# Attention over 64 pairs of heads, the pair's products on two column halves of one bank

**Profiler page.** How to read it: one execution, slowest core, us unless ns; L and a number is a source line. 1 busy time by engine, 2 the same in 40 slices (tenths; PEclk the granted TensorE clock), 3 DMA queues, 4 the chain that set the end, 5 groups by cost and what they waited for, 6 DMA issues and landing times. The chain is left out here.

```text
span 1397.8 us, 27895 instructions
## 1 busy us (share of the span) xinstructions
PE 1198.9 (86%) x7969; PEld 958.6 (69%) x7969; DVE 988.1 (71%) x2755; ACT 830.2 (59%) x2266; POOL 759.6 (54%) x949
## 2 busy tenths in 40 slices
PE   4888379997399999999999999999999995399991
PEld 3788369997276666677667767767677773399991
DVE  5998557776276687787777777777777773477873
ACT  3665334443266777777777777777777773244440
POOL 2266724444065555675775765765766755244443
PEclk9998589999599999999999999999999997699996
DMA  9991122221356655566665566655556650122216
GB/s 280 364 123 52 44 52 61 60 62 31 85 127 151 136 129 126 130 161 136 137 144 127 138 151 136 145 135 129 139 135 140 148 132 20 41 63 59 61 51 185
DMA packets 122657, 165.15 MB, mean 118 GB/s; under 512 B 40164, under 2 KB 84079, under 8 KB 122512
## 3 DMA queue, kind: packets, MB, share of 16 engines
q1 hardware_dynamic: 109648, 144.34, 44.1%
q0 software_dynamic: 8640, 16.93, 4.0%
q10 hardware_dynamic: 4224, 2.10, 0.5%
HBM read 26.59 MB, written 36.96 MB: 45 GB/s over the span
## 5 line engine op out<-in xcount | busy, mean ns | idle before, releaser
L1551 POOL TENSOR_TENSOR b_probs<-b_probs,b_recip 128x128 f32<-128x128 f32 (+3 forms) x512 | 352.1, 717 | 282.5 <-DVE b_recip L1775 282.5
L489 ACT ACTIVATE b_probs<-b_s_bank,b_neg_max 128x256 f32<-128x256 f32 (+3 forms) x512 | 267.3, 534 | 62.1 <-DVE b_neg_max L481 62.0
L1391 POOL DMA_INDIRECT y_rows<-f_y_sb,f_dest x142 | 139.2, 980 | 190.8 <-DVE f_y_sb L1364 185.6
L1599 PE MATMUL b_s_bank<-b_stack 128*128 128x256 f32 (+3 forms) x1024 | 216.4, 343 | 19.5 <-DMA b_stack<-b_qk 10.5
L481 DVE TENSOR_REDUCE b_neg_max<-b_s_bank 128x1 f32<-128x256 f32 (+3 forms) x512 | 214.3, 477 | 15.4 <-PE b_s_bank L473 13.6
L416 PE MATMUL b_ring<-ident,b_probs 128*128 128x128 f32 x1280 | 180.7, 283 | 25.9 <-DVE b_qk L351 25.2
L416 PEld LDWEIGHTS b_ring<-ident,b_probs 128*128 128x128 f32 x1280 | 137.1, 142 | 64.0 <-issue 28.0
L509 PE MATMUL b_pv_bank<-b_pt,b_v 128*64 128x512 f32 (+3 forms) x1024 | 166.1, 445 | 8.6 <-DVE b_y L1784 5.8
L1599 PEld LDWEIGHTS b_s_bank<-b_stack 128*128 128x128 f32 x1024 | 139.7, 192 | 43.1 <-ACT b_probs L489 22.4
L1334 ACT ACTIVATE f_hid_hi<-f_hid_bank 128x384 fp32r<-128x384 f32 x142 | 69.8, 492 | 157.2 <-PE f_hid_bank L1287 157.2
L509 PEld LDWEIGHTS b_pv_bank<-b_pt,b_v 128*64 128x64 f32 x1024 | 90.8, 136 | 92.5 <-issue 68.7
(11 more groups left out here) (305 smaller groups left out, 2846.5 us busy)
## 6 DMA issues: line engine op xcount, KB each, us to landing
b_stack<-b_qk SPq DMA_DIRECT2D x128, 384.0 KB, 4.9
b_stack<-b_qk SPq DMA_DIRECT2D x128, 256.0 KB, 4.9
x_sorted<-a_blank SPq DMA_DIRECT2D x64, 260.0 KB, 5.4
b_stack<-b_qk SPq DMA_DIRECT2D x128, 128.0 KB, 4.9
f_xs<-x_sorted SPq DMA_DIRECT2D x142, 65.0 KB, 1.9
b_yc<-y_rows SPq DMA_DIRECT2D x16, 256.0 KB, 4.2
f_yc<-y_rows SPq DMA_DIRECT2D x16, 256.0 KB, 5.2
y_rows<-f_y_sb,f_dest POOLq DMA_INDIRECT x142
```

Of the source, the lines that this page charges most:

```text
L489: nc.scalar.activation(probs[:, P_AT[i]:P_AT[i] + (i + 1) * P], s_tile(sc, i), ACT.Exp, bias=sc.neg_max[:, i:i + 1], accum_out=sums[:, i:i ...
L1391: nc.gpsimd.indirect_dma_start(out=g.y_rows, out_offset=bass.IndirectOffsetOnAxis(dest[:, i:i + 1], 0), in_=y_sb[i % NY][:], in_offset=Non ...
L1551: nc.gpsimd.tensor_tensor(part, part, recip[:, i:i + 1].to_broadcast([P, (i + 1) * P]), ALU.mult).then_inc(probs_done, 1)
L1599: nc.tensor.matmul(s_tile(sc, i), stack[u % 2][:, 0, i * P:i * P + P], stack[u % 2][:, part, 0:(i + 1) * P], start=(i == S_GROUPS[group][0 ...
```

**Starting point.**

| what | value |
|---|---|
| measured, median of 3 | 1401.85 us |
| profiled execution: its own time / span | 1399.56 us / 1397.8 us |
| score matmuls of the long attention, first and last start | 374.4 and 1158.1 us |
| busy over the span: PE, DVE, ACT, POOL | 1198.9, 988.1, 830.2, 759.6 us |
| mask matmuls of three even heads in a row start at | 600.97, 612.32, 624.26 us |
| granted TensorE clock from 500 to 1150 us | 1.00 |
| stack copies, issue to landing, 600 to 660 us: min/median/max | 4.1/4.9/5.6 us |

**Reference program.**

```python
# x: 8 sequences x 512 tokens x 128
def attn_b(x, Q, K, V, W):          # 16 heads, 64 wide
    q = einsum('qdh,bcd->bhcq', Q, x) * sq
    k = einsum('qdh,bcd->bhcq', K, x) * sq
    v = einsum('vdh,bcd->bhcv', V, x) * sv
    att = einsum('bhcq,bhCq->bhcC', q, k) / 64
    p = softmax(where(causal, att, -inf))
    y = einsum('bhcC,bhCv->bhcv', p, v)
    return einsum('dvh,bhcv->bcd', W, y) * c
x = x + attn_a(layernorm(x), ...)
x = x + ffn(layernorm(x), ...)
x = x + attn_b(layernorm(x), Q, K, V, W)
x = x + ffn(layernorm(x), ...)
```

**Patch.** The loop now runs over pairs of heads, and the engines' orders are rewritten around it. The product of both heads of a pair runs at once, the even head on one column half and the odd head on the other, so that the bank holds the pair's output as it stands: the copies and the addition that formed `y` are gone, and the low part is taken by VectorE instead of GpSimd. There are two `pt` buffers. Each pair's v is one ring entry, projected a step ahead. q and k are projected apart, with the transposes of the pair before in between. The odd head's masks stand behind its predecessor's last transposes. Its transposes are copied out by VectorE, ScalarE, ScalarE; the even head's by ScalarE, VectorE, VectorE, as before. The routing's work is assigned to steps of a pair. The diff, cut to its core:

```diff
-TURN_BY = ("act", "dve", "dve")
+TURN_BY = (("act", "dve", "dve"), ("dve", "act", "act"))
...
-PV_SIDES = ((0, 0), (1, 1), (2, 1), (3, 0))
-def head_pv_sides(nc, pv_bank, v_at, pt, full):
-    for j, side in PV_SIDES:
-        nth = nc.tensor.matmul(pv_bank[side * KD:side * KD + KD, j * P:T], v_at(j), pt[:, PT_AT[j]:PT_AT[j] + T - j * P],
-                               start=j < 2, stop=j > 1)
...
+def pair_pv(nc, pv_bank, v_at, pt, full):
+    for j in range(QT):
+        for side in range(2):
+            nth = nc.tensor.matmul(pv_bank[side * KD:side * KD + KD, j * P:T], v_at(side, j),
+                                   pt[side][:, PT_AT[j]:PT_AT[j] + T - j * P], start=j == 0, stop=j == QT - 1)
...
-                p = pair_behind(u, 3)
-                if p is not None:
-                    pool.wait_ge(y_hi_done, p + 1)
-                    nc.gpsimd.tensor_tensor(y_parts[1][:], y[:], y_parts[0][:].bitcast(F32),
-                                            ALU.subtract).then_inc(y_lo_done, 1)
...
         @block.tensor
...
+            for n in steps:
+                even, odd = 2 * n, 2 * n + 1
+                if paired(n):
+                    scores(even)
+                    masks(even)
+                if paired(n - 1):
+                    turned(even - 2, (0, 1, 2))
+                if paired(n + 1):
+                    project("q", n + 1)
+                if coming(n, TURNED) is not None:
+                    turn(coming(n, TURNED))
...
+                if paired(n - 2):
+                    output(n - 2)
+                if paired(n - 1):
+                    turned(odd - 2, (0,))
+                if paired(n + 1):
+                    project("k", n + 1)
...
+                if paired(n):
+                    scores(odd)
+                if paired(n - 1):
+                    turned(odd - 2, (1, 2))
+                if paired(n):
+                    masks(odd)
...
+                if paired(n + 1):
+                    values(n + 1)
+                if paired(n - 1):
+                    products(n - 1)
...
         @block.scalar
...
+            for n in steps:
+                if paired(n):
+                    exponentials(even, 0)
+                    exponentials(even, 1)
+                if paired(n + 1):
+                    part_hi("q", n + 1, q[0])
+                if coming(n, TURNED) is not None:
+                    xn_turned(coming(n, TURNED))
...
+                if paired(n):
+                    exponentials(even, 2)
+                if paired(n + 1):
+                    part_hi("k", n + 1, k[0])
...
+                if paired(n - 1):
+                    turned(odd - 2, 1)
+                    turned(odd - 2, 2)
+                if paired(n):
+                    exponentials(odd, 0)
+                    exponentials(odd, 1)
+                    exponentials(odd, 2)
...
+                    act.wait_ge(pv_full, 2 * n)
+                    wait(act, z_full, n - 1)
+                    nc.scalar.activation(y_parts[0][:], pv_bank[:], ACT.Copy).then_inc(y_hi_done, 1)
+                if paired(n + 1):
+                    split_hi(nc, act, rg, ("v", n + 1), v_half(n + 1))
...
+                if paired(n):
+                    turned(even, 0)
...
-                    nc.scalar.activation(y[row:row + KD, P:T], pv_bank[KD:P, P:T], ACT.Copy).then_inc(low_done, 1)
...
         @block.vector
...
+            for n in steps:
+                if paired(n):
+                    head_max(nc, dve, sc, even, 0)
+                    head_max(nc, dve, sc, even, 1)
+                if paired(n - 1):
+                    turned(even - 2, 1)
+                    turned(even - 2, 2)
+                if paired(n):
+                    head_max(nc, dve, sc, even, 2)
+                if paired(n + 1):
+                    part_lo("q", n + 1, q)
...
+                if paired(n - 1):
+                    turned(odd - 2, 0)
+                if paired(n + 1):
+                    part_lo("k", n + 1, k)
...
+                if paired(n):
+                    reciprocals(even)
+                    head_max(nc, dve, sc, odd, 0)
+                    head_max(nc, dve, sc, odd, 1)
+                    head_max(nc, dve, sc, odd, 2)
+                    reciprocals(odd)
...
+                if paired(n - 1):
+                    dve.wait_ge(y_hi_done, n)
+                    nc.vector.tensor_tensor(y_parts[1][:], pv_bank[:], y_parts[0][:].bitcast(F32),
+                                            ALU.subtract).then_inc(y_lo_done, 1)
...
-                    nc.vector.tensor_copy(y[row:row + KD, 0:P], pv_bank[0:KD, 0:P]).then_inc(y_done, 1)
-                    nc.vector.tensor_tensor(y[row:row + KD, P:T], pv_bank[0:KD, P:T], y[row:row + KD, P:T],
-                                            ALU.add).then_inc(y_done, 1)
```

More of the change, by code:

```diff
@@ L316, in split_by @@
     return ("act",) if key[0] in HI_ONLY else ("dve",) if key[0] in LO_ONLY else ("act", "dve")
-TURN_BY = ("act", "dve", "dve")
+TURN_BY = (("act", "dve", "dve"), ("dve", "act", "act"))
 def long_split_by(key):
     if key[0] == "turn":
-        return (TURN_BY[key[2]],)
+        return (TURN_BY[key[1] % 2][key[2]],)
     return ("act",) if key[0] == "v" else split_by(key)
@@ L500, in head_pv @@
     return last
-PV_SIDES = ((0, 0), (1, 1), (2, 1), (3, 0))
-def head_pv_sides(nc, pv_bank, v_at, pt, full):
-    for j, side in PV_SIDES:
-        nth = nc.tensor.matmul(pv_bank[side * KD:side * KD + KD, j * P:T], v_at(j), pt[:, PT_AT[j]:PT_AT[j] + T - j * P],
-                               start=j < 2, stop=j > 1)
-        if j > 1:
-            nth.then_inc(full, 1)
+def pair_pv(nc, pv_bank, v_at, pt, full):
[3 more added lines that the diff above has]
+                                   pt[side][:, PT_AT[j]:PT_AT[j] + T - j * P], start=j == 0, stop=j == QT - 1)
+            if j == QT - 1:
+                nth.then_inc(full, 1)
 class Plan:
@@ L1411, in attention_b @@
     NU = NB * NH
[L1412 to L1416, removed]
+    NPAIR = NU // 2
+    SUMMED, ADDED, SEEN, NORMED, TURNED = 0, 1, 1, 2, 3
+    Z_OUT, MEANT, APPLIED, ROWS, SCORED, COUNTED, SENT = 1, 2, 3, 4, 5, 6, 14
+    steps = range(-1, NPAIR + NP)
     turns = lambda u: [("turn", u, k) for k in range(len(PT_BANKS))]
-    def paired(u):
-        return u // 2 + 1 if u % 2 == 0 and 0 <= u + 2 < NU else None
@@ L1423, in coming, with paired @@
[L1423 to L1433, removed]
-    order = [("xn", 0)]
[L1436 to L1447, removed]
+    def paired(p):
+        return 0 <= p < NPAIR
@@ new lines, in coming, with leaving @@
+    def coming(n, h):
+        return n // NP + 1 if n % NP == h and 0 <= n // NP < NB - 1 else None
+    def leaving(n, h):
+        return n // NP - 1 if n % NP == h and 0 < n // NP <= NB else None
+    order = [("xn", 0)]
+    for n in steps:
+        even, odd = 2 * n, 2 * n + 1
+        if paired(n - 1):
+            order += turns(even - 2)
+        if paired(n + 1):
+            order.append(("q", n + 1))
+        if coming(n, TURNED) is not None:
+            order.append(("xn", coming(n, TURNED)))
+        if leaving(n, ROWS) is not None:
+            order.append(("rows", leaving(n, ROWS)))
+        if paired(n - 1):
+            order.append(turns(odd - 2)[0])
+        if paired(n + 1):
+            order.append(("k", n + 1))
+        if leaving(n, SCORED) is not None:
+            order.append(("scores", leaving(n, SCORED)))
+        if paired(n - 1):
+            order += turns(odd - 2)[1:]
+        if leaving(n, COUNTED) is not None:
+            order.append(("counts", leaving(n, COUNTED)))
+        if paired(n + 1):
+            order.append(("v", n + 1))
@@ L1456, in attention_b @@
         rt = Route(nc, ctx, "b_r", 1, pl, z)
-        n = Moments(nc, ctx, "b_n")
+        n_ = Moments(nc, ctx, "b_n")
         pv_bank = pb("pv_bank")
@@ L1463, in attention_b @@
         probs = [sb(f"probs{i}", [P, NPT], F32) for i in range(2)]
-        pt = sb("pt", [P, NPT], F32)
+        pt = [sb(f"pt{i}", [P, NPT], F32) for i in range(2)]
         sums = sb("sums", [P, QT], F32)
@@ L1467, in attention_b @@
         v = sb("v", [P, 2 * VW], F32)
-        y = sb("y", [P, T], F32)
         y_parts = (sb("y_hi", [P, T], F32R), sb("y_lo", [P, T], F32R))
@@ L1479, in attention_b @@
         pv_full = sem("pv_full")
-        low_done = sem("low_done")
-        y_done = sem("y_done")
         y_hi_done = sem("y_hi_done")
@@ L1492, in xn_at, with v_half @@
             return [part[:, b % 2 * T + cols.start:b % 2 * T + cols.stop] for part in (xn_hi, xn_lo)]
-        def v_parts(u):
-            quarter, i = u // VQ, u % VQ
-            return v[:, quarter % 2 * VW + i * VW // 2:quarter % 2 * VW + (i + 1) * VW // 2]
+        def v_half(p):
+            return v[:, p // 2 % 2 * VW + p % 2 * VW // 2:p // 2 % 2 * VW + (p % 2 + 1) * VW // 2]
         @block.sync
@@ L1534, in summed @@
                 nc.gpsimd.tensor_tensor(yc[0][:], yc[0][:], yc[1][:], ALU.add).then_inc(yc_summed, 1)
```

(244 more changed lines are left out.)

44 lines of the change are left out of this document (removed).

**Forecast.** A loop through the stack's DMA was to bound the pair: 12.9 us against 12.25, 42 us more over 64 pairs. Input copies added 5, the tail returned about as much, the DMA some more: 1436 us, range 1365 to 1470.

**After the run.** The kernel now needs 7.7% more time.

The change made the kernel slower: 1509.13 us (median of 4 runs, 1506.76 to 1517.13) against 1402.03 us in the same session. The ratio is 1.0775, 95% interval 1.075 to 1.0799, so 107.1 us more.

The account below looks back on a forecast made before the run.

Parts of the forecast that it names:

- a loop: Long attention: even head's masks through k's split and the stack's DMA to the next even scores set the pair, 12.9 us.
- The failed step: Long attention's pair: the loop sums to 12.9 us against 12.25, so 0.65 x 64 = 42 us more.
- that idle time: TensorE before the next even scores: its own order reaches them some 1.7 us before the stack lands, and it idles.
- The sequence's work in the loop: ScalarE's copy of the next sequence's input, in the loop's chain: about 0.6 us a sequence, 5 us.
- The work up to the end of k's low part: From the even masks: ScalarE's chain 4.7 us plus k's low part 0.64, so the DMA starts 5.4 us after them.
- From k's low part to the next scores: Stack's DMA, from the end of k's low part to the scores it releases: taken as 6.1 us.
- scores to masks: End of the loop, from the next even head's scores up to their masks: 1.4 us.
- a DMA that meets less traffic: The stack's DMA: meeting less traffic, it gives back some more time; no size stated.
- The tail: Behind the last head, no y to add and no GpSimd subtraction: gives back about as much as the input copy's 5 us.
- The product: TensorE, per pair: two products of 1.30 us become one of about 2.4, saving 0.2 us.
- The other side: DMA lands in 4.5 to 5 us or ScalarE overlaps better; TensorE stays the limit, 1348 us; chance of faster 0.28.

**Why the forecast had the direction and missed the size.**

The kernel took 1509.13 us; 1436 was forecast, with a range that ended at 1470.

**The main cause was named, and the runs show it.** The forecast was that the pair would be set no longer by TensorE's work but by a loop: the even head's masks, the work up to k's low part, the stack's DMA, the next even head's scores. The changed kernel's k is projected so late that TensorE runs out of work and waits 1.9 us per pair, on average, for the stack copy made from it. With k's projection and its split (and so k's entry in the ring) moved directly behind q's, and nothing else, the changed kernel took 1415.7 us, so 93.4 of the 107.1 us were the place of k. With the stack filled from the previous pair's q and k, which gives other scores and frees the DMA from the newest split, it took 1350.72 us, and TensorE's wait before the even scores was gone. With the odd masks back ahead of the transposes it took 1508.45 us, so their place is not the cause. The Trainium skill gives the rule that was broken, in "DMA: Bandwidth & Descriptors", section "Rules for kernel authors": "Issue the DMA early, do compute, wait on its semaphore late". This case agrees: each copy takes as long in both kernels (4.9 to 5.0 us from issue to landing), but k's low part, which releases it, ended 4.38 us after the even masks before and 6.52 after.

**The failed step: the mean pair was priced as a plain one, at 12.9 us.** Plain pairs, those without work for another sequence in the loop and at full clock, took about 13.0 us; the mean was 14.03. The forecast added 0.65 us to each pair's 12.25, or 42 us. The plain loop's own length is worth (13.0 - 12.3) x 64 = 45 us. The other 62 us were missed, in two terms:

- *The clock, about 23 us, not in the sum at all.* The forecast said that TensorE idles before the even scores, and took that idle time as the whole price. Behind such a wait of 2.14 us the granted clock was 0.59 for 4 us, ten transposes took 2.14 us instead of 1.26, and the way from the masks to k's low part grew from 5.92 to 7.02 us in the next round (716.35 to 723.37). That was the first of a sequence's eight steps, one for each pair of heads; with the clock kept up as told below, the way took 5.91 us on average in this step. These transposes lie in the loop, since q's projection stands behind them. With 12 needless matmuls (1.48 us) in each wait the clock stayed up and the kernel took 1485.82 us, 23.3 less; that is net of what the filling itself cost. The Trainium skill describes this in "TensorE: Matmul & The Clock Gate", section "HAM oscillation — how this bites in real kernels": matmul bursts that alternate with waits for a DMA start again at the lower clock. This case agrees in part: around the wait above the granted clock was 1.00, then 0.59, then 0.99, but it fell behind 23 of the 63 waits only, and stayed at 1.00 behind the others.
- *The sequence's work in the loop, about 39 us (107 - 45 - 23), priced at 5 us.* Only ScalarE's copy of the next input was counted, 0.6 us once in a sequence, and the routing's rows and the load of later rows at nothing. With the clock kept up, the pair took 14.45 us in the fourth step of a sequence and 15.55 in the fifth, against 13.0 in a plain one: 4.0 us in each of 8 sequences, some 32 of the 39.

The fourth step transposes the next sequence's input. These transposes are one more entry between q and k in the three-bank ring, so k takes the bank that q used, and its projection waits until q's low part has emptied it. In the kernel after the way to k's low part was 7.84 us here, against 5.86 in a plain step:

```profile
645.04 0.65 PE L473 MATMUL b_s_bank<-mask,ident_bf 128*128 128x256 bf16 x3
...
648.10 0.63 PE L1562 MATMUL b_ring<-ident,b_yc 128*128 128x128 f32 x4
...
649.63 0.69 DVE L351 TENSOR_TENSOR b_qk<-b_ring,b_qk 128x512 fp32r<-128x512 f32 x1 [0.74 <-ACT b_qk L345]
...
650.37 0.50 PE L81 MATMUL b_ring<-b_xn_hi,wb_k_hi 128*128 128x512 f32 x1 [0.49 <-DVE b_qk L351]
```

In the fifth step the way to k's low part is 7.87 us on average. Ahead of it, SyncE puts the load of a later sequence's rows between the even and the odd stack copy. The odd copy then lands late, q's high part waits for it, and k's projection waits for q's low part, because the routing's rows now lie between them in the ring. The timeline of the kernel after:

```profile
655.48 1.99 SPq L1500 DMA_DIRECT2D b_yc<-y_rows  x2
657.56 0.54 SPq L1508 DMA_DIRECT2D b_stack<-b_qk  x1
...
660.03 0.40 PE L473 MATMUL b_s_bank<-mask,ident_bf 128*128 128x256 bf16 x3
...
664.12 0.60 ACT L345 ACTIVATE b_qk<-b_ring 128x512 fp32r<-128x512 f32 x1 [1.03 <-issue]
...
664.85 0.69 DVE L351 TENSOR_TENSOR b_qk<-b_ring,b_qk 128x512 fp32r<-128x512 f32 x1 [1.89 <-ACT b_qk L345]
...
665.59 0.50 PE L81 MATMUL b_ring<-b_xn_hi,wb_k_hi 128*128 128x512 f32 x1 [1.50 <-DVE b_qk L351]
```

The DMA share was 0.85 from 658.6 to 664.1 us and 0.00 from there to 665.6, which is why the ScalarE row above, put down to "issue", is read as a wait for the stack copy. The part of each sequence task was not measured by a run of its own; the 39 us are the remainder, and the causes in the fourth and fifth step are read from the trace.

**The rest of the loop's terms.** The work up to the end of k's low part was taken as 5.4 us, from ScalarE's instructions alone. In a plain round it was 5.92, and the wait that ended last was another one: ScalarE was ready, and waited 0.29 us for k's projection, which ended 4.4 us after the masks, behind ten transposes, q's projection, an output product and four more transposes. So TensorE's own order set k's low part here, and that the forecast's path came out near it in length was partly luck. From k's low part to the next scores 6.1 us were taken, and it took 5.88; scores to masks were taken as 1.4 and took 1.39 at full clock. These errors nearly cancel. The parts of the forecast add up to 1444 us; the other 8 us down to 1436 stood for a DMA that meets less traffic, without a working, and the copies' median from issue to landing did not fall (4.9 to 5.0 us in both kernels).

**The tail** was to give back about 5 us, and gave 1.3 (238.4 us after the last score start instead of 239.7). Why so little came back was not measured.

**The product was sized right.** One product of about 2.4 us was forecast for two of 1.30; it is 2.37 us. The Trainium skill's page "TensorEngine Tiling (Array Packing)", section "Key Properties", says that different tiles of the array can load weights and multiply in parallel, and the trace agrees: in the new product the matmuls of the two halves start 5 to 8 ns apart, and each takes 0.27 to 0.64 us. Both versions already used both column halves, so the new form saves only 0.2 us.

**The other side** of the forecast, TensorE as the limit and 1348 us, would have held if the DMA were not on the path: with the stack filled from the previous pair's q and k the kernel took 1350.72 us.

**What to carry to other kernels.**

Before a loop is re-ordered for the busiest engine, follow each buffer that crosses steps through a DMA, and compare the time from its last producer to its first reader in the new order with what the trace shows that it takes (here 5.8 us). Place the producers of such a copy first in the step, and fill the time up to the reader with the work that nothing waits for. Price a new wait of TensorE by more than its length, and look at the steps that carry extra work: a loop without slack pays for everything that falls into it.

**What was not expected of the hardware.**

A wait of TensorE of about 2 us was enough for the granted clock to be at its lower level behind it in some rounds (2.14 us, then 0.59 for 4 us), while the same gap didn't cost the same each time: behind waits of 2.45 and 2.49 us scores to masks took 1.39 us, at full clock, and behind waits of 2.05 and 2.06 us it took 2.23 and 2.20 us. Over the 4 us behind the wait the granted clock was 0.50 to 0.68 in 23 of 63 pairs and 1.00 in the others; what decides between them stays open. Needless matmuls of 1.48 us inside the wait, which left a gap of 0.70 us, kept the clock at 0.99 to 1.00 on average.
